# A graph network's third mixing stage: one product moved to the end of TensorE's step, its reader to the front of VectorE's, and a normalisation written as a fused two-operand instruction

### What does this kernel compute?

```python
# end of layer 2 (side_embed is summed over edges before this stage)
bi_embed = x * side_embed
return side_embed @ W0.T + bi_embed @ W1.T
...
# layer 3, its query network, over all nodes (D = 128, NH = 16)
def _ln(x, g, b):
    mu = x.mean(-1, keepdims=True)
    var = ((x - mu) ** 2).mean(-1, keepdims=True)
    return (x - mu) * jax.lax.rsqrt(var + EPS) * g + b
def _mlp(x, w1, b1, g, beta, w2, b2):
    hdn = jax.nn.relu(_ln(x @ w1 + b1, g, beta))
    return hdn @ w2 + b2
...
q = _mlp(h, hq_w1, hq_b1, hq_g, hq_beta, hq_w2, hq_b2).reshape(-1, NH, dh)
```

### Which lines change?

TensorE's product into ps_o (pair s-8) is issued as the last of its step and not as the first. VectorE's instruction that reads ps_o (pair s-9) is issued as the first of its step and not as the last. The normalisation (xt - mean) * rstd is issued as `scalar_tensor_tensor`, with rstd as a second tensor operand that is broadcast over the row, and not as `tensor_scalar` with two per-partition scalars.

```diff
--- before.py
+++ after.py
@@ -1652,13 +1652,6 @@
                 pe.wait_ge(w_in, NWL)
                 pe.wait_ge(folded, 8)
                 for s in range(1, HT + 9):
-                    j = s - 8
-                    if 0 <= j < HT:
-                        after(pe, qT_ready, j)
-                        after(pe, q_kept, j, 1)
-                        for u in range(2):
-                            t = pe.matmul(ps_o[:, u * GO:(u + 1) * GO], qT[:, u, :], wq2[:], start=True, stop=True)
-                        t.then_inc(q_done, 1)
                     j = s - 1
                     if 0 <= j < HT:
                         after(pe, bi_ready, j)
@@ -1697,6 +1690,13 @@
                             pe.matmul(ps_m[:, u * D:(u + 1) * D], sT[:, u, :], w01[:, 0, :], start=True, stop=False)
                             t = pe.matmul(ps_m[:, u * D:(u + 1) * D], sT[:, 2 + u, :], w01[:, 1, :], start=False, stop=True)
                         t.then_inc(mixed, 1)
+                    j = s - 8
+                    if 0 <= j < HT:
+                        after(pe, qT_ready, j)
+                        after(pe, q_kept, j, 1)
+                        for u in range(2):
+                            t = pe.matmul(ps_o[:, u * GO:(u + 1) * GO], qT[:, u, :], wq2[:], start=True, stop=True)
+                        t.then_inc(q_done, 1)
 
             @block.scalar
             def _(act):
@@ -1770,6 +1770,13 @@
                 fold.end()
 
                 for s in range(1, HT + 10):
+                    j = s - 9
+                    if 0 <= j < HT:
+                        after(dve, q_done, j)
+                        nc.vector.scalar_tensor_tensor(
+                            out=kvq[:, j * 2 * KQ:(j + 1) * 2 * KQ].rearrange("p (w c) -> p w c", w=2)[:, :, 0:GO],
+                            in0=ps_o[:, 0:2 * GO].rearrange("p (w d) -> p w d", w=2), scalar=float(DH3) ** -0.5,
+                            in1=bq2[:].unsqueeze(1).broadcast_to([P, 2, GO]), op0=ALU.mult, op1=ALU.add).then_inc(q_kept, 1)
                     j = s - 4
                     if 0 <= j < HT:
                         after(dve, std_ready, j)
@@ -1791,8 +1798,9 @@
                         after(dve, h_turned, j, 2)
                         after(dve, hx_ready, j, 2)
                         for u in range(2):
-                            t = nc.vector.tensor_scalar(xh[:, j % 2, u, :], xt[:, j % 4, u, :], mv[:, j % 2, u, 0:1],
-                                                        rstd[:, j % 2, u:u + 1], ALU.subtract, ALU.mult)
+                            t = nc.vector.scalar_tensor_tensor(
+                                out=xh[:, j % 2, u, :], in0=xt[:, j % 4, u, :], scalar=mv[:, j % 2, u, 0:1],
+                                in1=rstd[:, j % 2, u:u + 1].broadcast_to([P, D]), op0=ALU.subtract, op1=ALU.mult)
                         t.then_inc(xh_ready, 1)
                     j = s - 7
                     if 0 <= j < HT:
@@ -1842,13 +1850,6 @@
                                 out=junk[:, u, :], in0=q1[:, j % 2, u, :], in1=q1[:, j % 2, u, :], scale=1.0 / D, scalar=EPS,
                                 op0=ALU.mult, op1=ALU.add, accum_out=var[:, j % 2, u:u + 1])
                         t.then_inc(qvar_ready, 1)
-                    j = s - 9
-                    if 0 <= j < HT:
-                        after(dve, q_done, j)
-                        nc.vector.scalar_tensor_tensor(
-                            out=kvq[:, j * 2 * KQ:(j + 1) * 2 * KQ].rearrange("p (w c) -> p w c", w=2)[:, :, 0:GO],
-                            in0=ps_o[:, 0:2 * GO].rearrange("p (w d) -> p w d", w=2), scalar=float(DH3) ** -0.5,
-                            in1=bq2[:].unsqueeze(1).broadcast_to([P, 2, GO]), op0=ALU.mult, op1=ALU.add).then_inc(q_kept, 1)
 
 
 G3 = 2
```

### What did one profiled run look like?

How to read it: one execution, slowest core, us unless ns; L and a number is a source line. 1 busy time by engine, 2 the same in 40 slices (tenths; PEclk the granted TensorE clock), 3 DMA queues, 4 the chain that set the end, 5 groups by cost and what they waited for, 6 DMA issues and landing times. The chain is left out here.

```text
span 14450.7 us, 262703 instructions
## 1 busy us (share of the span) xinstructions
PE 9794.0 (68%) x50536; PEld 8196.2 (57%) x50537; DVE 9465.3 (66%) x33123; ACT 4386.3 (30%) x11428; POOL 9225.1 (64%) x8713
## 2 busy tenths in 40 slices
PE   3566665798777774444444444589999999951886
PEld 1555555545666664444444444467777777741775
DVE  4667676766555555555555555567777788777777
ACT  2111111341000001111111111356666666631663
POOL 2777777104777774888888888357777777730113
PEclk9888889997555555666666666899999999975998
DMA  5444444354333333555555555545555555542885
GB/s 184 126 128 129 128 128 127 93 201 144 107 107 107 107 107 105 69 70 70 70 70 70 70 70 70 145 133 146 145 145 145 145 146 146 145 126 84 203 203 130
DMA packets 2083984, 1748.41 MB, mean 121 GB/s; under 512 B 655223, under 2 KB 1809496, under 8 KB 2069466
## 3 DMA queue, kind: packets, MB, share of 16 engines
q0 software_dynamic: 485696, 722.14, 24.9%
q1 hardware_dynamic: 1534746, 966.58, 23.7%
q10 hardware_dynamic: 63360, 57.70, 1.4%
HBM read 1281.70 MB, written 525.27 MB: 125 GB/s over the span
## 5 line engine op out<-in xcount | busy, mean ns | idle before, releaser
L1465 POOL DMA_INDIRECT scratch_side<-e_sums,e_index x1760 | 2773.6, 1576 | 549.4 <-issue 523.1
L1182 POOL DMA_INDIRECT e_msg<-scratch_hw,e_gidx x1760 | 1676.6, 953 | 1322.8 <-ACT e_gidx L1220 786.7
L580 POOL DMA_INDIRECT e_kv<-scratch_kv,e_gidx x1760 | 1730.9, 983 | 688.4 <-issue 512.9
L1960 POOL DMA_INDIRECT e_skv<-scratch_skv,e_gidx x1760 | 1751.9, 995 | 646.8 <-issue 542.8
L1480 PE MATMUL e_ps_j<-e_same,e_collect 128*128 128x128 f32 x3520 | 899.0, 436 | 1791.0 <-DVE e_same L1531 1791.0
L1480 PEld LDWEIGHTS e_ps_j<-e_same,e_collect 128*128 128x128 f32 x3520 | 770.0, 322 | 1911.1 <-DVE e_same L1531 1669.2
L1997 PE MATMUL e_ps_h<-l_kvq,e_spread 128*128 x3520 | 1508.6, 510 | 106.8 <-issue 58.0
L1210 PE MATMUL e_ps_a<-e_msg,e_collect 128*128 128x128 f32 x3520 | 904.0, 439 | 651.1 <-issue 365.9
L614 PE MATMUL e_ps_a<-e_vals,e_collect 128*128 128x152 f32 x3520 | 665.7, 340 | 894.1 <-DVE e_vals L701 892.5
L1210 PEld LDWEIGHTS e_ps_a<-e_msg,e_collect 128*128 128x128 f32 x3520 | 785.6, 328 | 685.6 <-issue 389.9
L614 PEld LDWEIGHTS e_ps_a<-e_vals,e_collect 128*128 128x128 f32 x3520 | 553.1, 217 | 1006.8 <-issue 552.3
(11 more groups left out here) (329 smaller groups left out, 23245.9 us busy)
## 6 DMA issues: line engine op xcount, KB each, us to landing
e_srow<-scratch_srcrow SPq DMA_DIRECT2D x440, 256.0 KB, 3.4
scratch_v<-e_vo SPq DMA_DIRECT2D x440, 256.0 KB
s_vin<-scratch_v SPq DMA_DIRECT2D x440, 256.0 KB, 3.0
scratch_hw<-m_hw SPq DMA_DIRECT2D x98, 1024.0 KB, 4.2
e_attr<-scratch_attr SPq DMA_DIRECT2D x1760, 34.0 KB
scratch_attr<-in_attr SPq DMA_DIRECT2D x68, 832.0 KB
e_dlr<-scratch_dlrow SPq DMA_DIRECT2D x440, 128.0 KB, 3.3
e_dlr<-scratch_dlrow ACTq DMA_DIRECT2D x440, 128.0 KB, 3.1
```

The source lines that it names most:

```text
L580: pool.indirect_dma_start(out=kv[:, b % KB, u, :], out_offset=None, in_=dram.kv, in_offset=bass.IndirectOffsetOnAxis(ap=gidx[:, b // KB, b ...
L1182: pool.indirect_dma_start(out=msg[:, b % KB, u, :], out_offset=None, in_=dram.hw, in_offset=bass.IndirectOffsetOnAxis(ap=gidx[:, b // KB, ...
L1465: pool.indirect_dma_start(out=dram.side[u], out_offset=bass.IndirectOffsetOnAxis(ap=index[:, b % KB, u:u + 1], axis=0), in_=sums[:, b % KB ...
L1960: pool.indirect_dma_start(out=skv[:, b % B3, u, :], out_offset=None, in_=dram.skv, in_offset=bass.IndirectOffsetOnAxis(ap=gidx[:, b // B3, ...
```

### What were the times without the change?

| what | value |
|---|---|
| median of 3 runs | 14493.53 us (14491.27 to 14494.07) |
| profiled execution, its own time | 14452.47 us |
| its span | 14450.7 us |
| mean granted TensorE clock, whole span | 0.783 of full speed |
| TensorE / VectorE / GpSimd / ScalarE busy, whole span | 68% / 66% / 64% / 30% |
| 9350 to 9390 us (in the stage): TensorE, VectorE, ScalarE, GpSimd busy of 40 us | 24.96, 24.97, 14.69, 9.20 us |
| the same stretch: granted clock, DMA share | 0.91, 0.55 |
| first and last xh normalisation | 9108.5 and 9497.3 us |

### What was expected?

No engine was taken as full: a loop of handovers bounds each step. The longer loop's 30 us and the lower clock's 17 us sum to +47 us, giving 14540 us, range 14500 to 14575; slower 0.77.

### What happened to the run time?

The kernel now needs 0.92% more time.

| | before | after |
|---|---|---|
| median | 14493.80 us (4 runs, 14491.27 to 14500.78) | 14627.66 us (4 runs, 14620.17 to 14634.80) |
| ratio | | 1.0092, 95% interval 1.0079 to 1.0104 |
| span of the profiled execution | 14450.7 us | 14633.0 us |
| first to last side activation in the stage | 9091.5 to 9476.2: 384.7 us | 9121.1 to 9633.6: 512.5 us |
| mean of 38 steps in steady state | 8.61 us | 11.82 us |

The kernel is slower by 134 us, 0.9%. From first to last side activation the stage is 128 us longer, so the loss lies in the stage. The two spans differ by more, 182 us; the profiled execution of before was itself 41 us quicker than its median, which covers most of that surplus. The stage's own length is the steadier measure.

A forecast was written before the change was run, and what follows sets the result against it.

The forecast's parts named there:

- VectorE's tail and TensorE's first product leave the old loop, but a longer loop closes through the wait of ps_kv for q1: Stage's step loop: side start, q1 addition, ps_kv to ps_o, qT, next side start; 9.3 us, 0.7 us more per step.
- The part of the block at the lower clock costs 0.4 us a step, 17 us in all: TensorE's block, wholly in the new loop, partly runs at the lower clock: an estimated 0.4 us per step, 17 us more.
- The fused form brings nothing, 0 to 0.1 us a step: VectorE's normalisation pair as scalar_tensor_tensor still waits for GpSimd: no gain, 0 to 0.1 us more.
- the rival: Fused normalisation on VectorE doesn't wait for GpSimd: pair 0.6 us, step about 8.3, time near 14480; faster 0.07, same 0.16.
- The count of steps: The longer loop's 0.7 us counts on about 42 of the stage's 49 steps, 30 us.

### Why was the prediction right in direction and wrong in size?

**The main cause.** Moving the ps_o product behind the projections (ps_kv and ps_p) puts them into a loop. ScalarE's qT has a single buffer and must not be written before ps_o has read it; the next side activation stands behind qT in ScalarE's list, VectorE's step behind that, and the projections behind VectorE's q1 addition. In this loop TensorE rests twice a step, 2.93 us ahead of the side transposes (ps_s) and 0.7 to 1.0 us ahead of ps_kv. With both gaps filled by 16 products that nobody reads, the granted clock went from 0.72 to 1.00 and the step took 9.46 us, against 8.61 before. Without them most of the projection block runs at 1.2 GHz, and the step takes 11.82 us. So of the 128 us that the stage grew, the longer loop makes 52 and the low clock in it 76. With the order of VectorE alone changed and ps_o left first on TensorE, the kernel took 14322.9 us, 149 us less than before on that chip: the loss comes with TensorE's half of the move. (That half wasn't run without VectorE's, so whether it costs as much by itself is open.)

**"VectorE's tail and TensorE's first product leave the old loop, but a longer loop closes through the wait of ps_kv for q1": right.** The prediction put this loop at 9.3 us at full clock (its terms add to 9.36); measured 9.46. Term by term: side start to the end of q1 4.76 forecast, 4.86 found; handover 0.1, found 0.15; ps_kv to ps_o about 2.9, found 3.13 at full clock; ps_o, qT and the next side start about 1.55, found 1.31. That the wait for q1 is in it was tested: with ps_kv issued ahead of ps_p, so that only ps_p waits for q1, the loss was 32 us instead of 134.

**"The part of the block at the lower clock costs 0.4 us a step, 17 us in all": this term failed.** It measured 2.36 us a step (11.82 less 9.46), six times as much, about 90 us over the 38 steady steps. The stage, 384.7 us before and 512.5 after, took 436.6 with both gaps filled, which leaves 76 of the 128 us to the clock. The prediction worked the 0.4 out from no row. It is of the size of what the clock costs in the old order, where a step in which TensorE's block began at the low level took 8.91 us, and the next one, at full clock, 8.26:

```profile
9276.04 0.73 PE L1660 MATMUL m_ps_o<-m_wq,m_qT 128*128 128x144 f32 x4 [2.58 <-DVE l_kvq L1848]
9276.60 0.60 PE L1667 MATMUL m_ps_s<-keep_ident,m_side 128*128 128x128 f32 x4
...
9284.29 0.77 PE L1660 MATMUL m_ps_o<-m_wq,m_qT 128*128 128x144 f32 x4 [3.60 <-DVE l_kvq L1848]
9284.85 1.05 PE L1667 MATMUL m_ps_s<-keep_ident,m_side 128*128 128x128 f32 x4
...
9293.21 0.73 PE L1660 MATMUL m_ps_o<-m_wq,m_qT 128*128 128x144 f32 x4 [2.58 <-DVE l_kvq L1848]
```

But there only the first part of TensorE's block, ps_o and the transposes, stood in the loop; the rest ran beside VectorE's work. In the new order 3 us of full-clock products stand in the loop, and ps_kv alone went from 1.02 to 2.05 us. The prediction said that the block was "now wholly in the loop" and didn't reprice it. It also counted one rest of TensorE, some 3 us, and not the second of 0.7 to 1.0 us ahead of ps_kv. With 8 unused products in the longer gap only, the granted clock was 0.89 and the steps mostly alternated between 9.45 and 11 us; with the second gap filled too it was 1.00. How the two rests share the clock's cost was not split further.

The low level lengthens the block, and a longer block lengthens the loop. The rest ahead of ps_s stays at 2.93 us whatever the clock, because it runs from the end of ps_o to the end of ScalarE's copy of ps_s: qT, qstd, two side activations and three copies, none of which TensorE's clock touches. So a slow step doesn't shorten the next rest, while in the old order rests of 3.6 and 2.6 us alternated (the rows above). The Trainium skill's page "TensorE: Matmul & The Clock Gate", in "What's actually happening", says that the throttled state is the default and that activity releases it. This case agrees: adding work took the granted clock from 0.72 to 1.00 and the kernel from 134 us above before to 52.

**"The fused form brings nothing, 0 to 0.1 us a step": right for its own work, not for what it does to the step.** Nor did the rival come true by which the two normalisations would no longer wait for GpSimd and take 0.6 us: the pair took 2.09 us against 1.98 before, and ended at 9310.25, behind GpSimd's addition that ended at 9310.09. At the end of the stage, where GpSimd has nothing left to do, the same pair takes 0.61 us:

```profile
9643.08 0.61 DVE L1801 SCALAR_TENSOR_TENSOR m_xh<-m_xt,m_mv,m_rstd 128x128 f32<-128x128 f32 x2
```

The page "SBUF — State Buffer" of the Trainium skill, in "Who interferes with whom", says that a VectorE instruction with two SBUF inputs contends with a GpSimd instruction that reads SBUF. The trace agrees with it, by 2.09 us beside GpSimd's additions and 0.61 without them.

In the old order the fused form alone cost 7 us (ratio 1.0006, 0.9997 to 1.0015). In the new order the moves alone came to 112 us and the whole change to 134, in separate measurements with overlapping intervals; the stage took 495.6 us without the fused form and 512.5 with it. With tensor_scalar the steps go 10.75, 12.15, 11.24 in turn, with the fused form mostly 11.41, 12.48. So 0.11 us of work seems to cost 0.39 us a step, by the way it shifts the low-clock stretches. That amplification is read from one profile of each and was not tested by itself.

**The count of steps** was right: about 42 forecast, 38 in steady state and a few at either side. 42 times 0.85 (9.46 less 8.61) is 36 us, where 30 was said. (The 8.61 itself holds some low clock, 0.89 granted, so 0.85 is less than the two orders differ by at full clock.) The direction was right; the range missed because of the clock's term.

### What carries over to other kernels?

Before moving an instruction in one engine's list, write out the loop that its semaphores close in the new order, and add everything that the engine does ahead of it. In this kernel the product that ScalarE needed before it could go on (ps_o) was best left early in TensorE's step, and its reader, for whose result only the next such product waits, was best put early in VectorE's: that order took 5.26 us a step, against 8.61 with the reader last and 11.43 with the product moved to the end as well.

A clock penalty measured where TensorE's block is off the loop isn't the price when the block is on it. Reprice the whole block at 1.2 GHz, count every rest within the step, and take that as one bound: here ps_kv alone went from 1.02 to 2.05 us. To split such a loss, fill the rests with products nobody reads: what remains at a granted clock of 1.00 is the order's own cost, 52 of the 134 us here. Fill them in two sizes, to see that the filling doesn't set the step itself.

### What did the runs show of the hardware?

Work that nobody needs made the changed kernel faster. 16 more 128x128 fp32 products in each step took the stage from 512.5 to 436.6 us (first to last side activation). 8 of them in the longer gap alone had brought it to 468.5.

With 8 of them a rest of 1.04 us ahead of ps_kv still went with the low level in about every second step, though the rest ahead of ps_s had been cut to 1.14 us. With 16 the rest ahead of ps_s was 0.82 us, none was listed ahead of ps_kv, and the granted clock stayed at 1.00.

The steady states are nearly periodic: with the moves alone 10.75, 12.15, 11.24 us in turn, with ps_kv ahead of ps_p 9.86, 9.87, 8.17, 9.65. So a mean of the clock over the stage hides two or three kinds of steps.
